# Reordered copies, earlier weight loads, full-width feed-forward products and moved unread products in a text, attention and expert kernel

### What is the reference?

```python
tok = einsum('bnd,ed->bne', patchify(x), W) + b            # [64, 196, 192]
h = 2 * emb[x_txt] + P                                      # [64, 77, 192]
for _ in range(2):
    q, k, v = split(h, 3)                                   # 64 columns each
    Q, K, V = relu(q @ Wq + bq), relu(k @ Wk + bk), relu(v @ Wv + bv)
    o = softmax(Q K^T * scale, per head) V
    t = batchnorm(h + o, g1, b1)                            # over batch and tokens
    h = batchnorm(t + (t @ Wf + bf), g2, b2)
h = concatenate([concatenate([cls, tok]) + pos_emb, h])     # [64, 274, 192]
h = h + linear_attention(layernorm(h), Wq, Wk, Wv, Wo) * sigmoid(layernorm(h) @ Wg)
n = layernorm(h)
h = h + (n + router_prob * expert(rms(n)))                  # top 1 of 16, capacity 64, F = 768
```

### Which lines change?

It has six parts.

- Weight tables of the fusion stage are held outside both stages and loaded by the text stage's queue, ahead of the last five patch blocks.
- In the feed-forward of a text layer the second image copy stands behind the first two maps on ScalarE, and TensorE waits for it at the third step.
- The second pair of feed-forward products has 128 output columns instead of 64; the added columns of the weights are zero and their results are not read.
- In the fusion stage ScalarE copies `oT` before the second half of `xT`, and TensorE waits for the latter two products later.
- Unread products are issued at the beginning of the fusion stage (four, and six more after the first two transposes) and of the expert stage (six).
- The unread products at the beginning of the two text layers (six and four in each) are gone.

```diff
@@ text_phase, queue
-            for u in range(1, IPAIRS):
+            for u in range(1, IPAIRS - LATE):
+                load_patches(u)
+            f_posb, f_bias, f_wq, ... = weights
+            sp.dma_start(f_posb[:], io["pos_emb"]).then_inc(weights_in, 16)
+            ...
+            sp.dma_start(f_tnum[:], io["tnum"].partition_broadcast(EXP)).then_inc(weights_in, 16)
+            for u in range(IPAIRS - LATE, IPAIRS):
                 load_patches(u)
@@ text_phase, ScalarE
                 take_image(u, ps_q)
-                take_image(u + 1, ps_pt[:, 1, :])
                 act.wait_ge(aff1_ready, layer + 1)
-                with act.Fori(0, FSTEPS // 4) as j:
+                def map_step(q, par):
+                    act.wait_ge(u_made, layer * FSTEPS + q + 1)
+                    act.activation(tb[:, par, 0, :], h[:, 0, ds(q * FCOL, FCOL)], ACT.Identity,
+                                   scale=aff1[:, 0, 0:1], bias=aff1[:, 1, 0:1])
+                    act.activation(tb[0:D1, par, 1, :], h[0:D1, 1, ds(q * FCOL, FCOL)], ACT.Identity,
+                                   scale=aff1[0:D1, 0, 1:2], bias=aff1[0:D1, 1, 1:2]).then_inc(t_ready, 1)
+                for q in range(4):
+                    if q == 2:
+                        take_image(u + 1, ps_pt[:, 1, :])
+                    map_step(q, q)
+                with act.Fori(1, FSTEPS // 4) as j:
                     for par in range(4):
...
+                        map_step(4 * j + par, par)
@@ text_phase, TensorE
-            def keep_busy(n):
-                for _ in range(n):
-                    pe.matmul(ps_pt[:, 1, 0:2 * D], ident[:], wf[:].rearrange("p c d -> p (c d)"), start=True, stop=True)
...
                     project(pair + 1, 1 - k // 2)
-                    if not has(b, -1):
-                        keep_busy(4)
...
                 pe.wait_ge(aff2_ready, layer + 1)
-                keep_busy(6)
                 project(layer * PAIRS, 0)
...
-                pe.wait_ge(image_copied, u + 2)
                 with pe.Fori(0, FSTEPS // 4) as j:
                     for par in range(4):
                         pe.wait_ge(t_ready, layer * FSTEPS + 4 * j + par + 1)
+                        if par == 2:
+                            pe.wait_ge(image_copied, u + 2)
...
-                        pe.matmul(second[0:D1, 0:FCOL], wf[:, 0, D0:D], lo, start=True, stop=False)
-                        pe.matmul(second[0:D1, 0:FCOL], wf[:, 1, D0:D], hi, start=False, stop=True).then_inc(f_ready, 1)
+                        pe.matmul(second[:, 0:FCOL], wf[:, 0, D0:2 * D0], lo, start=True, stop=False)
+                        pe.matmul(second[:, 0:FCOL], wf[:, 1, D0:2 * D0], hi, start=False, stop=True).then_inc(f_ready, 1)
@@ fusion_phase, queue
-            sp.dma_start(posb[:], io["pos_emb"]).then_inc(loaded, 16)
-            ...
-            sp.dma_start(tnum[:], io["tnum"].partition_broadcast(EXP)).then_inc(loaded, 16)
@@ fusion_phase, ScalarE
                     act.activation(xT[0:D1, p2, 1, 0:SEQ], B[6][0:D1, 0:SEQ], ACT.Copy)
-                    act.activation(xT[D1:128, p2, 1, 0:SEQ], B[6][0:D1, 0:SEQ], ACT.Copy).then_inc(xT_hi, 1)
                 if b2:
                     act.wait_ge(oT_turned, i - 1)
                     act.activation(oT[:, 0, 0:SEQ], B[1][:, 0:SEQ], ACT.Copy).then_inc(oT_ready, 1)
+                if a:
+                    act.activation(xT[D1:128, p2, 1, 0:SEQ], B[6][0:D1, 0:SEQ], ACT.Copy).then_inc(xT_hi, 1)
@@ fusion_phase, TensorE
+            def keep_busy(n):
+                for _ in range(n):
+                    pe.matmul(B[7][:], ident[:], txt[:, 0, 0:512], start=True, stop=True)
+            keep_busy(4)
             pe.wait_ge(loaded, 16 * LOADS)
             pe.wait_ge(made, MADE)
...
+                    if i == 0:
+                        keep_busy(6)
...
                         pe.wait_ge(xT_lo, i + 1)
-                        pe.wait_ge(xT_hi, i + 1)
                     for k in range(2):
...
                         for n in range(NC_):
+                            if k == 0 and n == 2 and a:
+                                pe.wait_ge(xT_hi, i + 1)
@@ moe_phase, TensorE
+            for _ in range(6):
+                pe.matmul(ps_y[:], ident[:], wo_low[:, 0, :, :].rearrange("p k n -> p (k n)")[:, 0:512], start=True, stop=True)
             turn_x(0, 0, 0)
```

More of the change, by code:

```diff
@@ L96, in sem, with text_phase @@
         return self.ctx.enter_context(self.nc.semaphore(f"{self.prefix}_{name}"))
-def text_phase(nc, io, h, aff2, ident, image_dram, sems):
+def text_phase(nc, io, h, aff2, ident, image_dram, weights, weights_in, sems):
     with ExitStack() as ctx:
@@ L113, in text_phase @@
         wv = S.sb("wv", [128, D])
-        wf = S.sb("wf", [128, 2, D])
+        wf = S.sb("wf", [128, 2, 2 * D0])
         vecs = S.sb("vecs", [128, 5, 2])
@@ L215, in _ @@
                 sp.dma_start(hv[SLICE:SLICE + 1, par, :], io["ones"]).then_inc(loaded, 16)
-            for u in range(1, IPAIRS):
+            for u in range(1, IPAIRS - LATE):
+                load_patches(u)
+            f_posb, f_bias, f_wq, f_wk, f_wv, f_wg, f_wo, f_wr, f_lnw, f_mask, f_rank, f_tnum = weights
+            sp.dma_start(f_posb[:], io["pos_emb"]).then_inc(weights_in, 16)
+            sp.dma_start(f_bias[:], io["tok_bias"]).then_inc(weights_in, 16)
+            for t, n in ((f_wq, "a_wq"), (f_wk, "a_wk"), (f_wv, "a_wv"), (f_wg, "a_wg")):
+                sp.dma_start(t[:], io[n]).then_inc(weights_in, 16)
+            sp.dma_start(f_wo[:], io["a_wo"].rearrange("(k p) n -> p k n", p=128)).then_inc(weights_in, 16)
+            sp.dma_start(f_wr[:], io["w_router"]).then_inc(weights_in, 16)
+            sp.dma_start(f_lnw[:], io["ln_w"].partition_broadcast(CH)).then_inc(weights_in, 16)
+            sp.dma_start(f_mask[:], io["mask"]).then_inc(weights_in, 16)
+            sp.dma_start(f_rank[:], io["rank"]).then_inc(weights_in, 16)
+            sp.dma_start(f_tnum[:], io["tnum"].partition_broadcast(EXP)).then_inc(weights_in, 16)
+            for u in range(IPAIRS - LATE, IPAIRS):
                 load_patches(u)
@@ L367, in _ @@
                 take_image(u, ps_q)
-                take_image(u + 1, ps_pt[:, 1, :])
                 act.wait_ge(aff1_ready, layer + 1)
-                with act.Fori(0, FSTEPS // 4) as j:
-                    for par in range(4):
[L372 to L377, removed]
+                def map_step(q, par):
[9 more added lines that the diff above has]
+                with act.Fori(1, FSTEPS // 4) as j:
+                    for par in range(4):
+                        map_step(4 * j + par, par)
                 if layer == 0:
@@ L639, in carry, with fusion_phase @@
     engine.sem_inc(sem, 1)
-def fusion_phase(nc, io, out, txt, txt_aff, ident, image_dram, rows_dram, table_dram, run, wo_low, wo_high, expert_i, offs_i, sems):
+def fusion_phase(nc, io, out, txt, txt_aff, ident, image_dram, rows_dram, table_dram, run, wo_low, wo_high, expert_i, offs_i, weights, weights_in, sems):
     with ExitStack() as ctx:
@@ L649, in fusion_phase @@
         tx = S.sb("tx", [128, 2, TXT])
[L650 to L659, removed]
+        posb, bias, wq, wk, wv, wg, wo, wr, lnw, mask, rank, tnum = weights
         tri = S.sb("tri", [CH, CH], BF16)
         ones = S.sb("ones", [CH, CH], BF16)
-        rank = S.sb("rank", [CH, NC_, EXP])
         minus_half = S.sb("minus_half", [CH, NC_])
-        tnum = S.sb("tnum", [EXP, TILES])
         rows0 = S.sb("rows0", [1, TILES])
@@ L714, in fusion_phase @@
         CUM = NC_ * RW
-        loaded, made, filled = S.sem("loaded"), S.sem("made"), S.sem("filled")
+        loaded, made, filled = weights_in, S.sem("made"), S.sem("filled")
         image_in = [S.sem("image_in0"), S.sem("image_in1")]
@@ L756, in load_image @@
                     sp.dma_start(image[1 - n:1 - n + IMG // 2, p2, n, :], image_v[ds(b, 1), n, :, :].rearrange("b t n -> (b t) n")).then_inc(image_in[p2], 16)
-            sp.dma_start(posb[:], io["pos_emb"]).then_inc(loaded, 16)
-            sp.dma_start(bias[:], io["tok_bias"]).then_inc(loaded, 16)
             sp.wait_ge(image_clear, 1)
@@ L1593, in build @@
                 "p e (k n) -> p e k n", n=D)
-            text_phase(nc, io, txt, txt_aff, ident, image_dram, S)
-            fusion_phase(nc, io, out, txt, txt_aff, ident, image_dram, rows_dram, table_dram, run, wo_low, wo_high, expert_i, offs_i, S)
+            weights_in = S.sem("weights_in")
+            W = Scope(nc, texts, "w")
+            posb = W.sb("pos_bias", [CH, 2, D])
+            bias = W.sb("bias", [CH, 2, D])
+            wq = W.sb("wq", [128, 2, DIM])
+            wk = W.sb("wk", [128, 2, DIM])
+            wv = W.sb("wv", [128, 2, DIM])
+            wg = W.sb("wg", [128, 2, D])
+            wo = W.sb("wo", [128, DIM // 128, D])
+            wr = W.sb("wr", [128, 2, RW])
+            lnw = W.sb("lnw", [CH, D])
+            mask = W.sb("mask", [CH, SEQ])
+            rank = W.sb("rank", [CH, NC_, EXP])
```

(9 more changed lines are left out.)

### What did one profiled run look like?

One profiled execution on the slowest core, in us unless ns is written; L12 is line 12 of the kernel. 1 busy time (PEld: TensorE's weight loads), 2 busy tenths in 40 slices (PEclk: granted clock), 3 DMA queues, 4 the chain that ended last, 5 costly groups with the idle time before them and its releaser, 6 DMA issues. The chain is left out here.

```text
span 2767.0 us, 83322 instructions
## 1 busy us (share of the span) xinstructions
PE 2638.3 (95%) x31036; PEld 2288.3 (83%) x31036; DVE 1686.4 (61%) x4771; ACT 1045.7 (38%) x2855; POOL 1407.8 (51%) x2075
## 2 busy tenths in 40 slices
PE   8999999999959999999999999999949999999998
PEld 8988885788638888888888888888749999999998
DVE  2108996799647877787778778778733333333332
ACT  1116664566434444444444544444301111111111
POOL 4404441344204676667667666766644444444443
PEclk9999999999979999999999999999959999999999
DMA  8970000000010111121121111111125555555563
GB/s 257 262 216 1 0 0 29 4 0 0 7 38 27 56 43 53 56 64 49 52 64 55 50 56 56 39 52 47 49 79 194 196 193 190 194 200 195 193 191 101
DMA packets 152495, 249.63 MB, mean 90 GB/s; under 512 B 47659, under 2 KB 112184, under 8 KB 152242
## 3 DMA queue, kind: packets, MB, share of 16 engines
q1 hardware_dynamic: 90530, 101.62, 12.8%
q10 hardware_dynamic: 35360, 99.89, 10.8%
q0 software_dynamic: 26352, 44.60, 4.7%
HBM read 185.06 MB, written 65.69 MB: 91 GB/s over the span
## 5 line engine op out<-in xcount | busy, mean ns | idle before, releaser
L1410 POOL DMA_INDIRECT out<-m_ob,m_ids x153 | 158.5, 1036 | 342.2 <-DVE m_ob L1545 337.1
L1533 DVE TENSOR_SCALAR m_hidT<-m_u 128x384 f32<-128x384 f32 x153 | 85.3, 557 | 277.0 <-PE m_u L1495 277.0
L1443 ACT ACTIVATE m_hidT<-m_u 128x384 f32<-128x384 f32 x153 | 75.1, 491 | 473.4 <-PE m_u L1495 473.4
L1489 PE MATMUL m_u<-m_xa,m_wi 128*128 128x128 f32 x1836 | 231.2, 276 | 1.3 <-ACT m_xa L1447 1.3
L1489 PEld LDWEIGHTS m_u<-m_xa,m_wi 128*128 128x128 f32 x1836 | 225.9, 193 | 2.2 <-issue 2.2
L855 POOL DMA_INDIRECT expert_table<-f_tid_i,f_slot x192 | 193.4, 1008 | 58.5 <-issue 53.3
L841 POOL TENSOR_TENSOR f_rs<-f_ve,f_minus_half 99x3 f32<-99x3 f32 x64 | 55.3, 864 | 282.7 <-DVE f_ve L1240 282.7
L1020 PE MATMUL f_quad<-f_wv,f_xT 128*99 128x256 f32 (+1 forms) x768 | 196.8, 391 | 0.0
L571 DVE TENSOR_REDUCE t_top<-t_scores 77x12 f32<-77x924 f32 x128 | 140.6, 1098 | 85.5 <-PE t_scores L440 85.5
L1545 DVE SCALAR_TENSOR_TENSOR m_ob<-m_y,m_rows 128x192 f32<-128x192 f32 x153 | 63.9, 418 | 197.1 <-PE m_y L1507 197.1
L864 POOL TENSOR_SCALAR f_ob<-f_rt 99x192 f32<-99x192 f32 x192 | 173.5, 914 | 18.0 <-DVE f_rt L1295 15.1
(11 more groups left out here) (278 smaller groups left out, 6983.1 us busy)
## 6 DMA issues: line engine op xcount, KB each, us to landing
m_wi<-in_wi ACTq DMA_DIRECT2D x153, 576.0 KB
t_patches<-in_patches SPq DMA_DIRECT2D x49, 768.0 KB, 5.2
token_rows<-f_rt SPq DMA_DIRECT2D x64, 150.0 KB
token_rows<-f_rt SPq DMA_DIRECT2D x64, 148.5 KB
image_rows<-t_image ACTq DMA_DIRECT2D x49, 192.0 KB, 5.2
f_image<-image_rows SPq DMA_DIRECT2D x128, 73.5 KB
token_rows<-f_rt SPq DMA_DIRECT2D x64, 116.7 KB
out<-f_ob SPq DMA_DIRECT2D x64, 74.2 KB
```

Source lines behind the costliest of these rows:

```text
L1410: pool.indirect_dma_start(out=out.rearrange("b t n -> (b t) n"), out_offset=bass.IndirectOffsetOnAxis(ap=idt[:, p:p + 1], axis=0), in_=ob[ ...
L1489: pe.matmul(ps_u[f // HC][:, c * TILE:(c + 1) * TILE], wi[:, w, f * 128:(f + 1) * 128], xa[:], start=(c == 0), stop=False, skip_group_chec ...
```

### How fast was the old version?

| What | Value |
|---|---|
| Median of three runs | 2771.67 us |
| The profiled execution, its time | 2768.78 us |
| Its span in the trace | 2767.0 us |
| TensorE (PE) busy | 2638.3 us, 95% |
| TensorE weight loads (PEld) busy | 2288.3 us, 83% |
| VectorE (DVE) busy | 1686.4 us, 61% |
| GpSimd (POOL) busy | 1407.8 us, 51% |
| ScalarE (ACT) busy | 1045.7 us, 38% |

### What did the forecast say?

TensorE was taken to bound the kernel, busy 95% of the span. Fusion head -10, expert head -3, feed-forward heads -5, width +1, copies -8, text heads 0 sum to -25 us: 2747 us, range 2736 to 2758.

### Faster or slower?

Faster: a run takes 1.1% less time than it did.

The changed kernel takes 2742.19 us, the median of four runs (2734.58 to 2747.54), against 2772.23 us for the kernel before. The ratio is 0.9887, with a 95% interval of 0.9876 to 0.9899, so the change is worth about 30 us. The profiled execution took 2747.54 us, the slowest of the four, so the trace shows a little less gain than the median.

A forecast was written before the change was run, and what follows sets the result against it.

The forecast's parts named there:

- the wide feed-forward products: Text layers' feed-forward: the wider second half makes a product's start interval 0.61 instead of 0.57 us, 1 us more.
- The text heads: Start of both text layers, unread products removed: 4 us gained, 4 us lost to a lower clock, sum 0.
- The fusion head: Start of the fusion stage: early weight tables give about 7 us less, ten unread products raising the clock 3 us less.
- The order of the copies: Fusion-stage attention: TensorE's 10.1 us wait in 64 turns, for the copy that now goes first, shrinks; 8 us less.
- The expert head: Start of the expert stage: unread products fit the wait for gathered rows, first twelve products leave half clock; 3 us less.
- The feed-forward heads: Feed-forward start in two text layers: map first gives 1.6 to 2.4 us each, plus a little clock; 5 us less.
- the two clocks: Clock gains from unread products at the starts of the fusion and expert stages: 3 us less forecast at each.

### Why the total was right, and most of its terms were wrong

The forecast was 25 us less, and 30 us less was measured (2772.2 to 2742.2 us). That the total came so close is luck, since errors of both signs cancelled. The main cause of the measured outcome is one that the forecast had with the wrong sign: the wide feed-forward products, 13 us of the gain.

- **The wide feed-forward products: forecast 1 us more, measured 13 us less.** With only this part changed the kernel took 2758.95 us, ratio 0.9947 (0.993 to 0.9964). It is the largest single part. The step that failed was to read the price of a narrow product from the start intervals of its rows: 0.61 us for a 128-column one, 0.57 us for a 64-column one, hence "wider costs more". All four intervals of a step held part of a hidden cost. A product is two instructions; the delay at a change of width falls in part ahead of the first and in part between the two (0.35 and 0.31 us to 64 columns, 0.35 and 0.36 us to 128, against 0.26 us without a change), so that every row got a share. What was never asked is why a 128-column product that takes 0.52 us at full clock among its like took 0.61 us here. The same four products in alternating order made a step take 2.76 us instead of 2.41 us, and all-wide ones 2.07 us: each change between 128 and 64 columns costs 0.17 us on average. In the weight loads of before the cost had been visible, as an idle time of 0.42 and 0.47 us in each step, ahead of the first narrow and of the first wide load. Why TensorE takes longer at a change of width is not shown: the runs give the size of the cost and the late weight loads.

- **The text heads: forecast neutral, measured 6 us more.** The kernel before without these ten unread products per layer took 2777.87 us, ratio 1.0019 (1.0009 to 1.0028). The mechanism had been named, a lost clock against products not run, but the loss was put at 4 us in all. In the second layer nothing is gained, since the products had run inside a wait for the staging copies, and TensorE then runs 24 us at a granted clock of 0.50 instead of 1.00: 5 to 6 us more between the image blocks around it. In the first layer the 4.1 us saved and the clock lost (0.50 instead of 1.00 in 200 to 216 us) nearly cancel. So the removal, which is a part of the change, takes something from the gain. Put back into the changed kernel, the products gave 2737.95 us, a difference of 4 us that by itself is not clear of the spread. The removal also explains most of the wider spread of the changed kernel (13 us in four runs): taken out alone the products left 11.2 us in ten runs against 5.6 us in nineteen with them, and put back into the changed kernel they left 4 us in four.

- **The fusion head: forecast 7 us from the tables and 3 us from the clock.** The tables alone gave 6.8 us (2765.4 us, ratio 0.9972), and TensorE's wait fell from 21.14 to 14.21 us. This term was right in size and mechanism: what released TensorE next was the clears and the text copy at the stage change. The 3 us for the clock were too many. In the changed kernel the unread products came late: from the last feed-forward product to the first transposes it took 16.1 us, and with the tables alone, without unread products, 14.2 us. Behind that the faster clock gives back about as much (granted clock 1.00 in 790 to 805 us, against 0.50 in 795 to 810 us with the tables alone). From the first normalized transposes to the last counting products the fusion stage went from 1224.3 to 1217.2 us, and with the copies reordered alone, without unread products, it took 1218.3 us. So about 1 us or less is left for the ten unread products. This compares single traces, and these products were not run alone.

- **The order of the copies: forecast 8 us, measured 5.6 us.** Alone it gave 2766.68 us, ratio 0.9979 (0.997 to 0.9989). TensorE's wait of 10.1 us for `oT` went as forecast. What was missed is the next chain: `f_ln` is made by ScalarE from a scale that GpSimd makes from VectorE's statistics. In the kernel before it ended 0.16 us ahead of TensorE's weight load (at 1007 us), and with shorter turns TensorE waits for it in 41 of 64 turns, 13 us in all. These waits and the gain don't add up to the old wait exactly, since small idle times between TensorE's records are modelled.

- **The expert head: forecast 3 us less, nothing found.** From the first transposes of rows to the first output product it took 9.8 us before and 9.9 us after. The six products filled the wait, and the granted clock, 0.50 until 2034 us, rose to 1.00 while they ran. But they ended 1.8 us before the rows came, and the first tiles' own work has gaps (0.46 and 0.87 us ahead of their first products): the granted clock was 1.00 in 2035 to 2040 us, then 0.61 in the next 5 us. That these gaps lowered it is not shown. The first twelve products fell from 2.90 to 1.95 us, and the next twelve rose from 1.58 to 2.90 us. With the text layers' products put back into the changed kernel, the same two groups took 2.07 and 1.58 us (granted clock 0.50 between them, in 2034 to 2037 us), and the stretch from the last counting products to the first output product was 0.9 us shorter. So the outcome depends on where the clock's changes fall. The two traces, 2.90 and 1.58 us for the same twelve products, are of two kernels, and no run isolates what sets it. The six products were not run alone either.

- **The feed-forward heads: forecast 5 us less.** They were not run alone. In the trace the second layer's first step waits 0.86 us instead of 2.45 us, and the clock no longer falls inside the head (it was 0.50 in 744 to 746 us before, and is 1.00 in 738 to 748 us after). Width, copies and tables give 13.1 + 5.6 + 6.8 = 25.5 us of the 34.1 us by which the kernel with everything but the removal is faster (2737.95 us). The 8.6 us left are shared by these heads and the unread products of the fusion and expert stages. By the traces of that kernel and of the width alone about 7 us of it are at the feed-forward heads: from the second image block to the end of the steps the first layer took 37.6 instead of 41.5 us and the second 38.4 instead of 41.5 us. That is a little over the forecast, but it is argued from single traces and not shown.

The sum of the wrong terms is 14 us too little for the width, 6 us too much for the text heads, 2.4 us too much for the copies and some 5 us too much for the two clocks. These nearly cancel. The 5 us between forecast and result lie within the 8.6 us that were not run part by part. The total was right with the parts wrong.

### What carries over to other kernels?

Where TensorE alternates between weights of unlike column counts, compare the start interval of a product with the interval of the same product among its like, before counting columns: here padding to full width, with results that nobody reads, made a stage's step 14% shorter (2.41 to 2.07 us), and grouping like widths gives part of that (2.76 to 2.41 us). Unread products in a wait may hold the clock over the work behind it, as at the second text layer, where it was 1.00 with them in the kernel before and 0.50 for 24 us without, and taking them out cost 5 to 6 us, or win little, as at the expert stage (nothing in one trace, 0.9 us in the other), where the granted clock fell to 0.50 again about 4 us after their end in both. These runs give no rule that tells the two cases apart. When a wait of 10 us, spread over many turns, is removed, look for the next chain that arrives just in time: here the one of `f_ln` took back a part, and of 10.1 us 5.6 us were gained.

### What did the runs show of the hardware that was not expected?

- A change of TensorE between weights of 128 and 64 columns (128 rows, float32, 308 columns streamed) costs 0.17 us on average: steps of four products took 2.07, 2.41 and 2.76 us with none, two and four changes. By the starts of single instructions it is 0.14 us to 64 columns and 0.20 us to 128. A 64-column product among its like was no shorter than a wide one: the starts lie 0.26 us apart in both.
- Without the products at the text head the granted clock stood at 0.50 for 24 us (1.00 in the same stretch of the kernel before), although TensorE was busy for 1.5 to 4.0 of every 4 us in that time.
